# A transformer block's projections in another order: queries and keys of both halves ahead of the values, the gate's halves with the router's logits and behind the quotients

**Trace summary.** One profiled execution on the slowest core, in us unless ns is written; L12 is line 12 of the kernel. 1 busy time (PEld: TensorE's weight loads), 2 busy tenths in 40 slices (PEclk: granted clock), 3 DMA queues, 4 the chain that ended last, 5 costly groups with the idle time before them and its releaser, 6 DMA issues.

```text
span 861.3 us, 13334 instructions
## 1 busy us (share of the span) xinstructions
PE 752.1 (87%) x4326; PEld 601.9 (70%) x4326; DVE 476.7 (55%) x1258; ACT 389.0 (45%) x927; POOL 412.1 (48%) x420
## 2 busy tenths in 40 slices
PE   5996998988797976788898899979999999999994
PEld 3675576576366544368787798969999989989451
DVE  3695798689578624333343333424444444444898
ACT  5583746643361452024454354534556556555000
POOL 0000001577666766746666556555556656665400
PEclk9998998999898887989989999999999999999998
DMA  9500010243345973546555666555566565659995
GB/s 324 169 1 0 1 50 24 92 156 107 115 148 183 407 314 117 211 133 214 192 184 189 210 218 199 184 178 177 187 202 194 173 189 189 192 161 346 393 411 218
DMA packets 82620, 158.30 MB, mean 184 GB/s; under 512 B 14446, under 2 KB 55667, under 8 KB 82296
## 3 DMA queue, kind: packets, MB, share of 16 engines
q1 hardware_dynamic: 58344, 96.60, 33.6%
q0 software_dynamic: 19968, 56.67, 18.4%
q10 hardware_dynamic: 4240, 4.19, 1.4%
HBM read 88.02 MB, written 73.57 MB: 188 GB/s over the span
## 4 chain that ended last, share of the span: by engine, by line
PE 57%; DVE 17%; ACT 10%; another core or an unknown queue 7%; issue 6%; DMA 1%; SPq 1%; ACTq 0%; DVEq 0%
PE ps_wide L1333 14%; PE ps_wide L1348 9%; PE ps_kv L1333 6%; PE ps_narrow L1321 5%; PE ps_wide L1095 5%; PE ps_wide L971 3%; PE ps_wide L1117 2%; ACT arena L900 2%; DVE arena L1655 2%; PE ps_kv L1000 2%; ACT arena L883 2%; PE ps_narrow L1108 1%; PE ps_kv L1357 1%; PE ps_kv L1117 1%
## 5 line engine op out<-in xcount | busy, mean ns | idle before, releaser
L560 POOL DMA_INDIRECT expert_rows<-arena,slot_i x192 | 193.4, 1007 | 240.1 <-DVE arena L1649 144.8
L666 POOL DMA_INDIRECT expert_outs<-arena,meta x224 | 218.5, 976 | 156.0 <-DVE arena L1864 104.3
L900 ACT COPY arena<-arena 128x512 f32 x224 | 127.6, 619 | 188.1 <-remote 98.4
L1864 DVE TENSOR_SCALAR arena<-ps_wide,meta 128x256 f32<-128x256 f32 x224 | 97.9, 479 | 171.4 <-remote 85.5
L1333 PE MATMUL ps_wide<-arena 128*128 128x128 f32 x1200 | 154.0, 280 | 15.7 <-issue 8.9
L1333 PEld LDWEIGHTS ps_wide<-arena 128*128 128x128 f32 x1200 | 147.7, 194 | 28.5 <-ACT arena L883 12.9
L1348 PE MATMUL ps_wide<-arena 128*128 x448 | 118.6, 388 | 2.3 <-issue 2.2
L1348 PEld LDWEIGHTS ps_wide<-arena 128*128 128x128 f32 x448 | 77.9, 194 | 10.9 <-issue 4.7
L1095 PE MATMUL ps_wide<-arena 128*128 128x512 f32 x160 | 74.9, 617 | 7.3 <-DVE arena L1545 7.3
L1333 PEld LDWEIGHTS ps_kv<-arena 128*128 128x128 f32 x592 | 73.0, 194 | 6.7 <-issue 2.6
L1333 PE MATMUL ps_kv<-arena 128*128 128x128 f32 x592 | 74.7, 279 | 2.9 <-issue 2.1
(11 more groups left out here) (236 smaller groups left out, 1023.9 us busy)
## 6 DMA issues: line engine op xcount, KB each, us to landing
arena<-expert_rows SPq DMA_DIRECT2D x224, 160.0 KB, 2.7
arena<-expert_outs SPq DMA_DIRECT2D x48, 512.0 KB, 12.1
arena<-w_experts SPq DMA_DIRECT2D x32, 384.0 KB
expert_rows<-pad_row SPq DMA_DIRECT2D x33, 160.0 KB
expert_outs<-arena,meta POOLq DMA_INDIRECT x224
out<-x ACTq DMA_DIRECT2D x7, 512.0 KB, 11.4
x<-x SPq DMA_DIRECT2D x3, 1024.0 KB, 10.9
h_cols<-arena SPq DMA_DIRECT2D x6, 512.0 KB
```

The source lines that it names most:

```text
L560: nc.gpsimd.indirect_dma_start(rows, bass.IndirectOffsetOnAxis(ap=slots_i[b % 2][:, t, k:k + 1], axis=0), hrows[b % 2][:, t, :], None, bou ...
L666: nc.gpsimd.indirect_dma_start(outs, bass.IndirectOffsetOnAxis(ap=meta_i[:, j % METAS, 1:2], axis=0), yb[j % OUTS], None, bounds_check=las ...
L900: last = nc.scalar.copy(wgu[:, j % 4:j % 4 + 1, :], wall[:, bass.ds(expert[j], 1), 0:DOWN])
L1864: v.tensor_scalar(yb[j % OUTS], ps_wide[:, 1, p % 2, j % DUO * D:(j % DUO + 1) * D], meta[:, j % METAS, 0:1], None, ALU.mult).then_inc(s_y ...
```

**Starting point.**

| | before |
|---|---|
| median of 3 executions, us | 861.66 (861.6 to 866.04) |
| the profiled execution, its own time / its span, us | 863.12 / 861.3 |
| mean granted TensorE clock, share of full speed | 0.949 |
| busy, share of the span: PE, DVE, ACT, POOL | 87%, 55%, 45%, 48% |
| first q projection of rounds 0, 1, 2, 3 starts at, us | 17.3, 82.1, 149.0, 215.6 |
| last residual addition of round 3 starts at, us | 293.1 |

**Task.**

```python
h = _layernorm(x) * (1 + ca) + sa
q, k, v, o_gate = h @ Wq.T, h @ Wk.T, h @ Wv.T, h @ Wg.T       # 8 heads of 32; q, k are then rotated (RoPE)
kv, ksum, vsum = einsum('bshd,bshe->bhde', k, v), k.sum(1), v.sum(1)
num = einsum('bshd,bhde->bshe', q, kv) * scale + vsum
den = einsum('bshd,bhd->bsh', q, ksum) * scale + seq_len
o = num / den + lepe_conv(v)                                    # 5 taps along the tokens
x = x + ga * ((o * o_gate) @ Wo.T)
h = _layernorm(x) * (1 + cb) + sb
x = x + gb * (experts(h, top 6 of softmax(h @ router.T)) + shared_expert(h))
```

**Change tried.** q and k of both halves are projected first; v0 goes to ps_kv, v1 to ps_wide, slot 0. In rounds 1 to 3 g0 is the projection among the logits, with the transposes of v1 among them too, and g1 is projected to ps_kv behind the transposes of the attended values. In round 0 g1 stays behind the numerators in ps_narrow. ACT and DVE follow this order: in rounds 1 to 3 the second norm and the copies of the router's inputs come ahead of the copies of v, in round 0 the sums of batch 1's norm do; DVE does taps 1 and 2 ahead of the softmax, tap 3 behind it (round 0: taps 1 and 2 before the mask, tap 3 before the quotients, tap 4 behind them). One residual addition moves ahead of the writing of the routing rows, and the waits of POOL's scatters are put to the new order.

```diff
--- before.py
+++ after.py
@@ -578,38 +578,36 @@
...
                 pool.wait_ge(s_wo, r * HALVES + 1)
-                scatter_rows(b, 44, 46)
+                scatter_rows(b, 43, 46)
...
@@ -763,20 +761,16 @@
                     nc.scalar.copy(v_sb[:, hf * TPH:(hf + 1) * TPH, :, 0:P],
                                    ps_kv[:].rearrange("p a (t c n) -> p (a t) c n", c=C, n=P)).then_inc(s_kvc, 1)
 
-                def copy_vt(hf, slot):
+                def copy_vt(hf, banks):
                     act.wait_ge(s_vp, b * HALVES + hf + 1)
                     for c in range(C):
-                        last = nc.scalar.activation(vt[:, c, PAD + hf * HALF:PAD + (hf + 1) * HALF], ps_wide[:, slot, c],
+                        last = nc.scalar.activation(vt[:, c, PAD + hf * HALF:PAD + (hf + 1) * HALF], banks[:, c],
                                                     ACT.Identity, accum_out=vsum_h[:, c, hf:hf + 1])
                     last.then_inc(s_vt, 1)
 
-                def copy_g(hf, slot):
+                def copy_g(hf, banks):
                     act.wait_ge(s_gp, b * HALVES + hf + 1)
-                    nc.scalar.copy(gt[:, :, hf * HALF:(hf + 1) * HALF], ps_wide[:, slot]).then_inc(s_g, 1)
-
-                def copy_g_narrow():
-                    act.wait_ge(s_gp, HALVES)
-                    nc.scalar.copy(gt[:, :, HALF:S], ps_narrow[:]).then_inc(s_g, 1)
+                    nc.scalar.copy(gt[:, :, hf * HALF:(hf + 1) * HALF], banks[:]).then_inc(s_g, 1)
...
@@ -823,33 +817,34 @@
                 if back:
                     act.wait_ge(s_squares[0], min(b + 2, B))
                     norm_sums(1, a, h2)
-                if front:
-                    copy_vt(0, 0)
-                    copy_vt(1, 1)
-                    copy_v(0)
-                    if not back:
-                        act.wait_ge(s_w, WAIT_W)
-                    first_tap()
-                    copy_g(0, 0)
-                if back:
-                    second_norm(a)
-                    if front:
-                        copy_v(1)
-                    else:
-                        shared_silu(1)
-                if follows and not back:
-
+                if front and not back:
                     act.wait_ge(s_x_rest, 16 * (B - 1))
                     norm_sums(0, 1, hrow_even[:, :, 0:D])
-                if back:
-                    for p in range(PAIRS):
-                        copy_h2(p)
-                if front and back:
-                    copy_g(1, 1)
-                if front and not back:
+                    copy_vt(0, ps_kv)
+                    copy_vt(1, ps_wide[:, 0])
+                    act.wait_ge(s_w, WAIT_W)
+                    first_tap()
+                    copy_v(0)
+                    copy_g(0, ps_wide[:, 0])
                     copy_v(1)
                     act.wait_ge(s_squares[0], 2)
                     norm_sums(0, 2, hrow_even[:, :, 0:D])
+                if back:
+                    second_norm(a)
+                    if not front:
+                        shared_silu(1)
+                    copy_h2(0)
+                    copy_h2(1)
+                    if front:
+                        copy_vt(0, ps_kv)
+                    copy_h2(2)
+                    copy_h2(3)
+                if front and back:
+                    copy_vt(1, ps_wide[:, 0])
+                    first_tap()
+                    copy_v(0)
+                    copy_v(1)
+                    copy_g(0, ps_wide[:, 1])
                 if back:
                     exponentials()
                     copy_rows(0)
@@ -859,11 +854,14 @@
                 if back:
                     copy_rows(2)
                 if front and not back:
-                    copy_g_narrow()
+                    copy_g(1, ps_narrow)
                 if back:
                     copy_rows(3)
                 if follows:
                     copy_h1(b + 1, 0)
+                if front and back:
+                    copy_g(1, ps_kv)
+                if follows:
                     copy_h1(b + 1, 1)
...
-                def project(w, rhs, hf, slot, done):
+                def project(w, rhs, hf, banks, done):
                     for m in range(C):
                         for c in range(C):
-                            last = mm(ps_wide[:, slot, m], w[:, c, m * P:(m + 1) * P], rhs[:, c, hf * HALF:(hf + 1) * HALF],
+                            last = mm(banks[:, m], w[:, c, m * P:(m + 1) * P], rhs[:, c, hf * HALF:(hf + 1) * HALF],
                                       start=(c == 0), stop=(c == C - 1))
                     last.then_inc(done, 1)
...
@@ -1103,6 +1101,9 @@
                         wide = mm(ps_wide[:, slot, m], w[:, c, m * P:(m + 1) * P], rhs[:, c, hf * HALF:(hf + 1) * HALF],
                                   start=(c == 0), stop=(c == C - 1))
                         pe.wait_ge(s_h2t, a * PAIRS + PAIRS)
+                        if front and i == 2:
+                            pe.wait_ge(s_kvc, b * HALVES + 1)
+                            turn_v(1)
                         for t in (2 * i, 2 * i + 1):
                             for d in range(C):
                                 last = mm(ps_narrow[:, 0, t * E:(t + 1) * E], h2t[:, d, t * P:(t + 1) * P], wr[:, d, :],
...
@@ -1185,37 +1186,39 @@
                     project_rows(wk, h1t, 0, 1, s_qkp)
                     if first:
                         mod_rows()
+                    pe.wait_ge(s_h1, b * PAIRS + 4)
                     pe.wait_ge(s_qkread, b * 4 + 1)
-                    project(wv, h1t, 0, 0, s_vp)
-                    pe.wait_ge(s_h1, b * PAIRS + 4)
-                    pe.wait_ge(s_qkread, b * 4 + 2)
-                    project(wv, h1t, 1, 1, s_vp)
-                    pe.wait_ge(s_vt, b * HALVES + 1)
-                    if back:
-                        pe.wait_ge(s_x2, b * HALVES)
-                    else:
+                    if first:
+                        project_rows(wk, h1t, 1, 0, s_qkp)
+                        pe.wait_ge(s_qkread, 2)
+                        project(wq, h1t, 1, ps_wide[:, 1], s_qkp)
                         pe.wait_ge(s_gates, 1)
-                    turn_v(0)
-                    project(wg, h1t, 0, 0, s_gp)
-                    pe.wait_ge(s_vt, b * HALVES + 2)
-                    if first:
-                        project_rows(wk, h1t, 1, 1, s_qkp)
+                        project(wv, h1t, 0, ps_kv, s_vp)
+                        pe.wait_ge(s_qkread, 3)
+                        project(wv, h1t, 1, ps_wide[:, 0], s_vp)
+                        pe.wait_ge(s_vt, 1)
+                        turn_v(0)
+                        pe.wait_ge(s_vt, 2)
+                        project(wg, h1t, 0, ps_wide[:, 0], s_gp)
                         pe.wait_ge(s_kvc, 1)
                         turn_v(1)
-                        pe.wait_ge(s_g, 1)
-                        project(wq, h1t, 1, 0, s_qkp)
+                        second_columns()
                     else:
-                        project(wq, h1t, 1, 1, s_qkp)
-                        pe.wait_ge(s_kvc, b * HALVES + 1)
-                        turn_v(1)
+                        project(wq, h1t, 1, ps_wide[:, 0], s_qkp)
+                        pe.wait_ge(s_x2, b * HALVES)
+                        project(wv, h1t, 0, ps_kv, s_vp)
                         turn_h2(0)
                         turn_h2(1)
-                        pe.wait_ge(s_g, b * HALVES + 1)
-                        project_rows(wk, h1t, 1, 0, s_qkp)
+                        pe.wait_ge(s_qkread, b * 4 + 2)
+                        project_rows(wk, h1t, 1, 1, s_qkp)
                         turn_h2(2)
                         turn_h2(3)
                         pe.wait_ge(s_qkread, b * 4 + 3)
-                        among_logits(wg, h1t, 1, 1, s_gp)
+                        project(wv, h1t, 1, ps_wide[:, 0], s_vp)
+                        pe.wait_ge(s_vt, b * HALVES + 1)
+                        turn_v(0)
+                        pe.wait_ge(s_qkread, b * 4 + 4)
+                        among_logits(wg, h1t, 0, 1, s_gp)
...
@@ -1244,7 +1247,8 @@
                 if front:
 
                     pe.wait_ge(s_kvc, (b + 1) * HALVES)
-                    pe.wait_ge(s_qk, 3 if first else b * 4 + 4)
+                    pe.wait_ge(s_qk, b * 4 + 4)
+                    pe.wait_ge(s_vt, b * HALVES + 2)
...
@@ -1257,22 +1261,14 @@
                     if back:
                         turn_rows(0)
                         turn_rows(1)
-                    else:
-                        second_columns()
 
                     pe.wait_ge(s_kvm, b + 1)
-                    if first:
-                        pe.wait_ge(s_qk, 4)
-                    pe.wait_ge(s_g, 1 if first else b * HALVES + HALVES)
+                    pe.wait_ge(s_g, b * HALVES + 1)
                     numerators(0)
                     numerators(1)
...
                     if first:
                         pe.wait_ge(s_bcol, 2)
```

(68 more changed lines are left out.)

**Outcome.** New time over old: 0.9883, so faster.

The changed kernel takes 855.13 us, the median of 10 executions (851.68 to 859.2), beside 863.9 us (860.25 to 872.5) for the kernel before on the same chip. The medians lie 8.8 us apart. The ratio, measured over all these executions, is 0.9883, with a 95% interval of 0.9842 to 0.9923: 10.1 us less, between 7 and 14. The profiled execution of the changed kernel took 852.97 us, its span is 851.1 us; TensorE's mean granted clock went from 0.949 to 0.957.

The account below looks back on a forecast made before the run. In rounds 1 to 3 PE was taken to bound the part up to the logits, DVE the part behind. About 10 us there plus 3 in round 0 made 13, cut to 11 for waits: 850.5 us, range 840 to 860.

Parts of the forecast that it names:

- 3 us on round 0: Round 0: two of three taps leave the stretch between quotients and output projection, 5 us; 3 us left after ScalarE's sums.
- 10 on rounds 1 to 3: Rounds 1 to 3: earlier logits, 2 us a round, and more clock, 1 to 1.5 us a round; about 10 us.
- 2 off for waits: Whole kernel: part of the 13 us sum may be lost to waits among three engines, so 11 us forecast.
- what I took off: Round 0: ScalarE sums batch 1's norm, 3.21 and 3.95 us, ahead of the copies of v, and may wait for x.
- The earlier logits: Rounds 1 to 3: one projection, 3.67 us, leaves PE's part up to the router's logits; counted as 2 us a round.
- The clock: Rounds 1 to 3: second gate half fills PE's idle time ahead of the output projection, keeping more clock; 1 to 1.5 us a round.
- The later stages should only shift: Stages after the rounds: they only move in time; no gain or loss was counted for them.
- The way to a slower kernel: Gate half and copy delay three rounds' output projections, 13.7 us; round 0's sums delay v 7.2 us: 868 to 869 us; slower 0.11.

**Why the prediction was right, and what in it was off.**

I had forecast 850.5 us, 11 less than the 861.66 then at hand; measured were 855.13 us beside 863.9, by the ratio 0.9883 10.1 less. The outcome was right, and so nearly was the sum; its terms were not. I had put 3 us on round 0 and 10 on rounds 1 to 3, and taken 2 off for waits; in the totals it was 7.2 and 2.9. That the sum came out so close was luck: one error made up for the other.

**The main cause of the measured outcome is that in round 0 two of DVE's convolution taps were moved off the way to the output projection, into time that the new order of the projections left free: 7.2 of the 10.1 us.** Round 0 went from 64.8 to 57.5 us. With its taps put back where they were, in the changed kernel, it took 65.4 us again and the kernel 863.04 us, a ratio of 0.9966 instead of 0.9883: 7.2 us. The rest of the change, with round 0's taps back, was worth 2.9 us in the total, between 0 and 6. In the profiles rounds 1 and 2 did gain as much as round 0, from 133.5 to 126.3 us (126.1 to 129.5 in the other profiles with the changed order), but it didn't reach the end: in the profile with round 0's taps back all of it was gone at the start of the expert stage (383.7 us, 382.9 before).

**Round 0 was put at 3 us; it brought 7.3.** This term was sized too low. Two of three taps between the quotients and the output projection were rightly counted as 5 us; missing was that PE then runs the first output projection at full clock, in 3.69 us instead of 5.92. A shorter wait alone doesn't give that: in the changed kernel PE waited 2.26 us ahead of it (7.21 before), in the old order with the same taps moved 2.06 us, and there the projection took 5.38 us; PE's mean granted clock had been 1.00 from 50 us on in the one, and 0.50 from 56 to 60 us in the other. And what I took off, ScalarE's sums of the next batch's norm ahead of the copies of v, didn't show: the k by v products started at 49.47 us, 49.45 before. The new order is a condition of it: with the taps moved alone in the kernel before, round 0 won 1.6 us and the total stayed (0.999), since tap 2 then delays the mask by 1.9 us, and the small operations for the norms' inverse roots come between tap 3 and the quotients. With both halves' q and k projected ahead of v, DVE rotates the second half's in the 5.6 us that it had spent waiting, and does the inverse roots there too.

**The earlier logits were put at 2 us a round, because a projection leaves PE's way to them.** In round 1 the gain was larger, but that was not its reason. The logits ended 31.2 us behind the round's start, 36.8 before, and from the softmax to the closing (where DVE adds the taps to the quotients and multiplies by the gate) it took 18.6 us instead of 16.6, since tap 3 stands there now: net 3.4 us, counted to the start of the closing. But before the change DVE was busy too until the softmax: its taps 2 and 3 ended at 118.69 us, PE's logits at 118.72, the softmax began at 118.83. So taking PE's work away alone could win nothing there, and it didn't: in the old order with the gate half taken out, the logits ended 0.7 us earlier and the softmax began 0.1 us earlier, right behind DVE's taps. (In round 2 of the kernel before it did wait 1.09 us for the logits.) What brought the softmax forward by 5.4 us, from 36.9 to 31.6 behind the round's start, is that DVE did less ahead of it and stood still less. Its busy time up to there fell from 28.92 to 26.53 us, a tap of 2.5, and its idle time from 8.0 to 5.1 us, since it rotates the second half's q and k ahead of its wait for ScalarE's first tap. These are that wait, before and after:

```profile
101.49 0.16 DVE L1711 TENSOR_TENSOR arena<-arena 128x2 f32<-128x2 f32 x1 [4.01 <-ACT arena L795]
```

```profile
101.03 0.16 DVE L1708 TENSOR_TENSOR arena<-arena 128x2 f32<-128x2 f32 x1 [1.71 <-ACT arena L789]
```

PE has to bring the logits forward as well, or the softmax would wait for them; which part of the order does that was not run by itself.

**The clock was put at 1 to 1.5 us a round.** It gave 3.1 us in round 1 (6.75 to 3.69 us for the 16 matmuls), 1.5 in round 2 and 2.0 in round 3. All profiles agree: in rounds 1 to 3 of the five kernels with the gate half behind the transposes of the attended values, these 16 matmuls took 3.62 to 3.69 us each time, and in those of the three kernels without it 5.10 to 6.75. The step had one misreading: of the 15.1 us that PE waited ahead of output projections, 7.2 were in round 0, where the gate half was not moved. With the gate half put ahead of the k by v products instead, they took 5.36 us again in round 1, and the round 64.5 us instead of 60.5. The Trainium skill, in "TensorE: Matmul & The Clock Gate", under "HAM oscillation — how this bites in real kernels", describes a kernel whose groups of matmuls begin at half rate after each wait, there on DMA. These traces agree where PE was idle for 2.52 us, waiting for DVE, and then slow, or busy with 3.60 us of projection and then at full clock. They also show that the last wait alone doesn't tell: behind 0.56 us in round 2 of the kernel before the 16 matmuls took 5.13 us, behind 2.26 us in round 0 of the changed one 3.69.

**"The later stages should only shift" and ten microseconds in rounds 1 to 3 was the step that failed.** In the total all of the change but round 0's taps was worth 2.9 us. In the profiles rounds 1 and 2 brought 7.2 us, and round 3 with the middle round nothing: 167.6 us before, 167.7 after. Round 2 won 3.7 us up to the closing and lost 2.9 behind it, where ScalarE stood for 6.87 us, with no releaser that the trace can name, ahead of a copy that PE had made possible at about 184.4 us; that copy came at 188.06 us, and PE's next transposes came after it. The DMA queues show one packet of 16 KB of instructions in that stretch, from 184.0 to 185.0 us; whether loading instructions has to do with it was not tested. In round 3 and the middle round, DVE, PE, ScalarE and GpSimd stand still together several times for 2 to 3 us; the middle round grew from 92.7 to 100.0 us. Putting off the burst of expert weights, the strongest suspect, did not remove that: the standstill came before the burst. The cause of the standstills stays open. The expert stage was 4.0 us longer in this profile; over all eight it ranges from 477.7 to 485.6 us without a pattern, so I take it for scatter.

**The way to a slower kernel**, the late gate half and its copy on the way to the output projection in three rounds, didn't come about: in round 1 the projection ran while DVE was still at its last tap and the closing, and PE waited 0.46 us for DVE ahead of the output projection.

**What to carry to other kernels.**

Before moving an operation off a critical stretch, find the idle time that it is to fill: two taps were worth nothing in the total until other DVE work had been drawn into a wait of 5.6 us. Where two engines end at about the same time ahead of a step, taking work from one of them wins nothing: look at what the other was doing. Where TensorE idles just ahead of a group of matmuls, count twice for matmuls put there, once for the place that they leave and once for the clock of what follows. And don't carry a gain per round over to rounds in which another engine has begun to do something new: measure the first and the last one.

**What the runs showed of the hardware.**

While GpSimd's scatters of rows run, which begin at about 136 to 147 us, all engines stand still together now and then. In the changed kernel this was so from 273.0, 292.9, 310.6 and 347.3 us on, in the kernel before from 226.9, 310.4, 328.1 and 365.8 us on, for 1.4 to 3 us each time. The trace then names no releaser ("remote") for the first instructions behind them, and in the program I find nothing that all of them would wait for at once. None was seen between the loading of x and 200 us, in any of the eight profiles. The DMA engines were full in some of them (a share of 1.01 from 310 to 312 us in the kernel before) and not in others (0.23 from 309 to 313 us in the changed one). Whether the scatters bring them about, or something else, was not tested.

Small matmuls run alone can run at a lower clock than with large ones among them. The 32 matmuls of 32 columns took 5.56 us by themselves, behind a wait of 1.67 us, at a mean granted clock of 0.63. In the kernel before, with three pairs of 512 columns among them, each group of 8 took 0.97 to 1.08 us, about 4.0 in all, at 1.00; and all of it together took 6.3 us (from 112.4 to 118.7 us).

The output projection's 16 matmuls of 256 columns took 3.62 to 3.69 us in 15 of 15 rounds in which 8 matmuls of 512 columns (3.60 us) ran shortly ahead of them, and 5.10 to 6.75 us in 9 of 9 in which they didn't (rounds 1 to 3 of all eight profiles). The wait directly ahead of them was 0.56 to 4.79 us in the slow ones of the kernel before.
